# The second router of a two-layer gated block, computed by chunks inside the attention and the experts

### What does this kernel compute?

```python
x = x + tanh(g_xattn[1]) * L1_xattn(layernorm(x), ctx, ctx, mask, ...)   # 16 heads of depth 16
x = x + tanh(g_ffn[1]) * L1_ffn(layernorm(x), ...)

def L1_ffn(x, ...):
    shared = silu(x @ sh_up_w + sh_up_b) @ sh_down_w + sh_down_b
    scores = softmax(xf @ gate_w.T)                  # 8 experts
    topk_w, topk_i = top_k(scores, 2)
    topk_w = topk_w / (topk_w.sum(-1, keepdims=True) + 1e-20)
    comb = (one_hot(topk_i, 8) * topk_w[..., None]).sum(axis=1)
    ye = silu(xf @ up_w[e] + up_b[e]) @ down_w[e] + down_b[e]     # every e, hidden size 256
    return einsum('ned,ne->nd', ye, comb) + shared
```

### What was edited?

The router of the second layer becomes `ChunkRouter`, which serves one chunk of four batches. The first three chunks run as side jobs of the second attention: logits (RL) after the older pair is transposed, the VectorE stages at heads 1, 3, 5, 7, 9 of the next pair, then the transpose of the gates (RG); each chunk's gates are stored from there. The last chunk runs in the first chunk's steps of the experts. The experts stage has one block: each expert is loaded and split just before its first use, the shared expert first and in two halves. The logits are now made with tokens as rows, without a transpose. In the start of the second attention GpSimd's and ScalarE's preparatory work is reordered.

```diff
 def side_jobs1(batch, h, odd, pair):
...
+    if odd and h == 12 and routed_chunk(pair) is not None:
+        jobs.append(("RL", older, ()))
+    if not odd and h == 11 and routed_chunk(pair - 1) is not None:
+        jobs.append(("RG", batch - 3, ()))
+def routed_chunk(pair):
+    return pair // 2 - 1 if pair % 2 == 0 and 2 <= pair < PAIRS else None
...
 # attention1, SyncE
+                if (c := routed_chunk(pair - 2)) is not None:
+                    turn = plan.latest(name, pair, (0, 0), "RG")
+                    sp.wait_ge(job_dve, plan.count(turn, "dve"))
+                    sp.dma_start(dram["gates"][:, c * TC:(c + 1) * TC], gatesT[:, c * TC:(c + 1) * TC])\
+                        .then_inc(gates_out, 16)
 # attention1, TensorE
+                elif j.kind == "RL":
+                    turned_in = plan.latest(name, pair, j, "XT")
+                    pe.wait_ge(job_dve, plan.count(turned_in, "dve"))
+                    ins = route.logits(pe, b // BPC, bank)
+                elif j.kind == "RG":
+                    ins = route.turn_gates(pe, b // BPC, bank)
 # attention1, GpSimd
-            closing.root(pool, 0)
+            for b in range(CLOSED_FIRST):
+                closing.root(pool, b)
+            closing.gather(pool, CLOSED_FIRST)
             pool.wait_ge(mask_in, 16)
...
-            for b in range(1, CLOSED_FIRST):
-                closing.root(pool, b)
-            for b in range(CLOSED_FIRST, CLOSE_AHEAD + 1):
-                closing.gather(pool, b)
-            inputs.pad_values(pool, values_padded)
             inputs.pad_context(pool, 1)
-            inputs.spread_bv(pool)
-            inputs.split_low(pool, "o", w_low["o"])
...
                     split_low(1, 1)
-                    inputs.clear_keys(pool, keys_cleared)
+                    inputs.spread_bv(pool)
+                    for b in range(CLOSED_FIRST + 1, CLOSE_AHEAD + 1):
+                        closing.gather(pool, b)
                     for b in range(CLOSED_FIRST, CLOSE_AHEAD):
                         closing.root(pool, b)
+                    inputs.split_low(pool, "o", w_low["o"])
+                    inputs.pad_values(pool, values_padded)
+                    inputs.clear_keys(pool, keys_cleared)
...
 # attention1, ScalarE: in the prologue, then among the heads
-                            inputs.split_high(act, "o")
-                            split_high(1, 1)
-                        read(name, pair, j)
+                        read(name, pair, j)
+                        if j.kind == "K" and j.args == (DC - 1,) and j.batch == 0:
+                            split_high(1, 1)
+                            inputs.split_high(act, "o")
...
+                    if (local, h) == (1, 14) and routed_chunk(pair) is not None:
+                        asked = plan.latest(name, pair, (local, h), "RL")
+                        act.wait_ge(job_dve, plan.count(asked, "dve"))
+                        route.exponents(act)
 # attention1, VectorE; ROUTE_AT = (1, 3, 5, 7, 9)
+                if j.kind == "RL":
+                    ins = route.less_maximum(dve, b // BPC, bank)
+                elif j.kind == "RG":
+                    c = b // BPC
+                    ins = dve.tensor_copy(gatesT[:, c * TC:(c + 1) * TC], bank[0:E, 0:TC])
...
+                    if (local, h) == (1, 15) and (c := routed_chunk(pair)) is not None:
+                        route.stage(dve, c, 1)
+                    if local == 0 and h in ROUTE_AT and (c := routed_chunk(pair - 1)) is not None:
+                        route.stage(dve, c, 2 + ROUTE_AT.index(h))
...
-class Router:
+class ChunkRouter:
+    def logits(self, pe, c, bank):
+        for j in range(BPC):
+            at = slice((BPC * c + j) * S, (BPC * c + j + 1) * S)
+            for d in range(DC):
+                ins = three_pass(pe, bank[0:S, j * E:(j + 1) * E], [x[:, d, at] for x in self.t.xT],
+                                 [w[:, d, :] for w in self.t.router_w[1]], d == 0, d == DC - 1)
+        return ins
+    def turn_gates(self, pe, n, bank):
+        pe.wait_ge(self.ready, n + 1)
+        for j in range(BPC):
+            ins = pe.transpose(bank[0:E, j * S:(j + 1) * S], self.gates[:, j, :], self.t.ident[0:S, 0:S])
+        return ins
+    def less_maximum(self, dve, n, bank):
+        logit = bank[0:S, 0:BPC * E].rearrange("s (b e) -> s b e", e=E)
+        self.link(dve, dve.tensor_reduce(self.one[:], logit, AX.X, ALU.max), n, 1)
+        return dve.tensor_tensor(self.prob[:], logit, self.per_token(self.one, E), ALU.subtract)
+    def link(self, dve, ins, n, k):
+        ins.then_inc(self.chain, 1)
+        dve.wait_ge(self.chain, self.LINKS * n + k)
+    def stage(self, dve, n, k):
+        prob, top = self.prob, self.top
+        if k == 1:
+            dve.wait_ge(self.exp_done, n + 1)
+            self.link(dve, dve.tensor_reduce(self.one[:], prob[:], AX.X, ALU.add), n, 2)
+            self.link(dve, dve.reciprocal(self.inv[:], self.one[:]), n, 3)
+            self.link(dve, dve.tensor_tensor(prob[:], prob[:], self.per_token(self.inv, E), ALU.mult), n, 4)
...
 # experts1; the first block is gone; LOGITS_AT, READ_AT, EXP_AT, STAGES_AT, TURN_AT, COPY_AT = 2, 3, 4, 5, 13, 14
+        ON_POOL = (1, 2)
+            load(0)
+            load(1)
+            sp.dma_start(b2[:], dram["L1_ffn_down_b"]).then_inc(b2_in, 16)
+            sp.dma_start(gatesT[:, 0:LAST * TC], dram["gates"][:, 0:LAST * TC]).then_inc(gatesT_in, 16)
+            load_gates(0)
+            for i in range(2, 6):
+                load(i)
+            load_gates(1)
+            for i in range(6, NE):
+                load(i)
...
 # experts1, ScalarE
+                    if name == "first":
+                        if k == 0 and i + 3 < NE:
+                            high_of(i + 3)
+                        if s == EXP_AT:
+                            act.wait_ge(logits_read, 1)
+                            route.exponents(act)
...
+            for i in range(3):
+                high_of(i)
             walk(act, part)
 # experts1, VectorE
+                    if name == "first":
+                        if k == 0 and i + 2 < NE and i + 2 not in ON_POOL:
+                            low_of(i + 2)
+                        route_last(s)
...
+            low_of(0)
             walk(dve, part)
 # experts1, TensorE
+                if c == 0 and k == 0:
+                    pe.wait_ge(*((w_low["dve"], 1) if i == 0 else low_made(i)))
...
+                    if name == "first" and at == LOGITS_AT:
+                        route.logits(pe, LAST, o_ps).then_inc(logits_done, 1)
+                    if name == "first" and at == TURN_AT:
+                        route.turn_gates(pe, 0, o_ps).then_inc(gates_turned, 1)
```

More of the change, by code:

```diff
@@ L298, in __init__, with side_jobs0 @@
         self.pair, self.kind, self.batch, self.args, self.step = pair, kind, batch, args, step
-def side_jobs0(batch, h, odd):
+def side_jobs0(batch, h, odd, pair):
     nxt, prev, older = batch + 1, batch - 1, batch - 2
@@ L329, in side_jobs0, with side_jobs1 @@
     return jobs
-def side_jobs1(batch, h, odd):
+def side_jobs1(batch, h, odd, pair):
     after, nxt, prev, older = batch + 2, batch + 1, batch - 1, batch - 2
@@ L373, in _listed @@
                 for local in range(self.tail if pair == PAIRS else 2) for h in range(H)
-                for j in side_jobs(local, h, local == 1) if 0 <= 2 * pair + j[1] < B]
+                for j in side_jobs(local, h, local == 1, pair) if 0 <= 2 * pair + j[1] < B]
     def of(self, name, pair, where=None):
@@ L1210, in attention1 @@
     TURN_AFTER, VALUES_AFTER = 3, 4
[L1211 removed]
+    plan = Plan(side_jobs1, prologue, ("K", "Q", "V", "XT", "XC"), ("K", "Q", "RB", "OP", "XT", "XC", "RL", "RG"),
                 BANKS, 2)
@@ L1253, in attention1 @@
         inputs.use_bank(s_ps[SCORE_BANKS - 1])
+        route = ChunkRouter(nc, ctx, t, sem, "ra_")
+        gatesT = sb("gatesT", [E, (NTC - 1) * TC])
+        gates_out = sem("gates_stored")
         w_low = inputs.w_low
@@ L1346, in stack_queries @@
                         .then_inc(qx_in[local], 16)
-        SPLIT_AT = 12
+        SPLIT_AT, ROUTE_AT = 12, (1, 3, 5, 7, 9)
         n_pads = 4
@@ L1588, in part @@
                     split_low(1, 1)
-                    inputs.clear_keys(pool, keys_cleared)
+                    inputs.spread_bv(pool)
+                    for b in range(CLOSED_FIRST + 1, CLOSE_AHEAD + 1):
+                        closing.gather(pool, b)
                     for b in range(CLOSED_FIRST, CLOSE_AHEAD):
                         closing.root(pool, b)
+                    inputs.split_low(pool, "o", w_low["o"])
+                    inputs.pad_values(pool, values_padded)
+                    inputs.clear_keys(pool, keys_cleared)
+                    for k in range(4):
+                        pool.memset(probs[k][:, SC:KT * KR], 0.0).then_inc(pads, 1)
                     split_low(2, 0)
@@ L1717, in read @@
                     return
```

(231 more changed lines are left out.)

12 lines of the change are left out of this document (4 added, 8 removed).

### What did one profiled run look like?

How to read it: one execution, slowest core, us unless ns; L and a number is a source line. 1 busy time by engine, 2 the same in 40 slices (tenths; PEclk the granted TensorE clock), 3 DMA queues, 4 the chain that set the end, 5 groups by cost and what they waited for, 6 DMA issues and landing times. The chain is left out here.

```text
span 1564.4 us, 33909 instructions
## 1 busy us (share of the span) xinstructions
PE 1403.9 (90%) x12036; PEld 1263.0 (81%) x12036; DVE 977.6 (62%) x2334; ACT 903.6 (58%) x2315; POOL 497.9 (32%) x531
## 2 busy tenths in 40 slices
PE   1899999999999999994499999859999999669998
PEld 0778888888888888874399999848888988459997
DVE  6555666666666666663344544348888888466665
ACT  3455555555555555541489988648888888432222
POOL 5112322222222222233466656353333331220000
PEclk9999999999999999995699999969999999779999
DMA  5211111101111111000676666179898887231100
GB/s 168 99 37 38 42 38 41 34 23 40 43 43 42 43 42 43 4 9 6 229 268 226 229 241 237 47 149 165 157 169 170 158 150 116 75 132 43 53 12 22
DMA packets 100331, 151.85 MB, mean 97 GB/s; under 512 B 25942, under 2 KB 86942, under 8 KB 99878
## 3 DMA queue, kind: packets, MB, share of 16 engines
q1 hardware_dynamic: 94662, 142.40, 34.0%
q0 software_dynamic: 4096, 6.57, 1.6%
q10 hardware_dynamic: 1408, 0.72, 0.3%
HBM read 124.24 MB, written 41.91 MB: 106 GB/s over the span
## 5 line engine op out<-in xcount | busy, mean ns | idle before, releaser
L1007 ACT ACTIVATE a_probs<-a_ps_scores,a_minus_max 100x361 f32<-100x361 f32 x256 | 144.2, 563 | 186.4 <-DVE a_minus_max L1070 186.4
L1070 DVE TENSOR_REDUCE a_minus_max<-a_ps_scores 100x2 f32<-100x722 f32 x128 | 116.2, 908 | 107.1 <-PE a_ps_scores L885 106.2
L1626 ACT ACTIVATE a_probs<-a_ps_scores,a_minus_max 100x361 f32<-100x361 f32 x256 | 148.4, 580 | 31.8 <-DVE a_minus_max L1704 31.5
L1077 DVE COPY a_probsT<-a_ps_probsT 121x600 f32<-121x600 f32 x128 | 100.1, 782 | 96.0 <-PE a_ps_probsT L894 93.0
L1704 DVE TENSOR_REDUCE a_minus_max<-a_ps_scores 100x1 f32<-100x361 f32 x256 | 134.0, 526 | 35.2 <-PE a_ps_scores L1490 34.9
L894 PE MATMUL a_ps_probsT<-identity,a_probs 100*121 100x100 f32 x768 | 132.3, 282 | 0.7 <-DVE a_probsT L1077 0.6
L894 PEld LDWEIGHTS a_ps_probsT<-identity,a_probs 100*121 100x121 f32 x768 | 107.9, 186 | 25.0 <-issue 17.2
L103 PE MATMUL a_ps_ring<-a_ctxT_hi,a_wk_hi 128*128 128x362 f32 x320 | 119.0, 372 | 8.1 <-PEq L91 5.6
L1499 PE MATMUL a_ps_probsT<-identity,a_probs 100*121 100x100 f32 x768 | 120.2, 265 | 1.5 <-DVE a_probsT L1710 0.8
L1499 PEld LDWEIGHTS a_ps_probsT<-identity,a_probs 100*121 100x121 f32 x768 | 115.6, 185 | 5.4 <-issue 3.8
L103 PE MATMUL a_ps_ring<-a_wv_hi,a_ctxT_hi 128*121 128x512 f32 (+1 forms) x288 | 113.8, 395 | 2.1 <-ACT a_values L1653 2.1
(11 more groups left out here) (378 smaller groups left out, 4583.0 us busy)
## 6 DMA issues: line engine op xcount, KB each, us to landing
e_w_raw<-in_moe_w_dram SPq DMA_DIRECT2D x80, 512.0 KB, 6.5
a_keys_stacked<-keys_scratch SPq DMA_DIRECT2D x96, 181.0 KB
moe_x_scratch<-in_ctxT_dram SPq DMA_DIRECT2D x16, 1008.0 KB
a_ctx_raw<-in_ctxT_dram SPq DMA_DIRECT2D x33, 361.0 KB, 3.1
e_gate<-gates_scratch SPq DMA_DIRECT2D x4, 1600.0 KB, 7.1
keys_scratch<-a_kT_hi SPq DMA_DIRECT2D x16, 362.0 KB, 8.3
keys_scratch<-a_kT_lo SPq DMA_DIRECT2D x16, 362.0 KB, 8.9
e_x_rows<-moe_x_scratch SPq DMA_DIRECT2D x20, 256.0 KB, 2.8
```

The lines of the kernel that those rows point to most:

```text
L1007: act.activation(probs[h % 4][:, 0:SC], s_ps[h % 2][0:S, 0:SC], ACT.Exp, bias=minus_max[:, h % 4:h % 4 + 1], accum_out=row_sum[:, local, h ...
L1070: dve.tensor_reduce(minus_max[:, h % 4:h % 4 + 2], s_both[0:S, :, 0:SC], AX.X, ALU.max, negate=True).then_inc(neg_max, 1)
L1077: dve.tensor_copy(pT[h // 2 % 2][:], t_both[0:KR, :, 0:KT * S].rearrange("k a (t s) -> k a t s", s=S))\
L1626: act.activation(probs[h % 4][:, 0:SC], s_ps[score_bank(local, h)][0:S, 0:SC], ACT.Exp, bias=minus_max[:, h % 4:h % 4 + 1], accum_out=row_ ...
```

### How long did it take before?

| what | value |
|---|---|
| profiled execution, its own time | 1566.12 us |
| its span | 1564.4 us |
| TensorE matmul busy | 1403.9 us, 90% |
| VectorE busy | 977.6 us, 62% |
| ScalarE busy | 903.6 us, 58% |
| GpSimd busy | 497.9 us, 32% |

### What did the forecast say?

The prediction took the bound to be a 32 us seam before the experts with TensorE nearly idle. It summed 12 + 3 - 9 = 6 us faster: 1562 us, range 1551 to 1571.

### What happened to the run time?

The kernel needs nearly the same time, 0.45% more.

Both are medians of five runs. The changed kernel is slower: ratio to the kernel before 1.0045, 95% interval 1.0034 to 1.0056, 5 to 9 us. The profiled execution took 1575.7 us, with a span of 1573.9 us against 1564.4.

A forecast was written before the change was run, and what follows sets the result against it.

The forecast's parts named there:

- the seam: Between second attention and first expert matmul: 18 us won, less 3 for VectorE and 2.5 for TensorE work, leaving about 12 us.
- the attention's start: Before the second attention: reordered GpSimd work frees the second batch's root earlier; VectorE's norm waited 2.96 us; 3 us won.
- the 3 us a chunk: Router chunks in the second attention: 24 short matmuls and four transposes each on TensorE cost 3 us, 9 in all.
- The counter-case: In the attention, roughly 4 us a chunk of VectorE router work delays row maxima: about 1575 us; chance of slower 0.14.

### Why was the prediction wrong?

The prediction was 1562 us (its sum gives 1562.9), 6 us faster, as 12 us won at the seam before the experts, plus 3 us at the attention's start, less 9 us for the router inside the attention, 3 us for each of three chunks. The kernel took 1577.12 us, against 1569.15 before.

**The main cause.** The router's work inside the second attention costs 23.5 us, 7.8 a chunk: with that work left out and everything else of the change kept, the kernel took 1553.57 us. The step that failed is the 3 us a chunk: it counted TensorE's busy time, and put at nothing the waits, the clock and VectorE's stages. This term was 14.5 us too small, where the forecast missed by 15; the other two, 3 us too much at the start and 2 too little at the seam, nearly cancel.

**What the 23.5 us are.** Built up from the kernel with no router in the attention, the logits with the two VectorE operations that read them added 11.6 us (1565.17 us), the gate transposes with their copies 5.5 us more (1570.69 us), and VectorE's stages with the exponentials 6.4 us more (1577.12 us). From the other end, 20 of the 24 logits matmuls taken out of the change saved 10.5 us. The shares of the transposes and of the stages are rough: by the ratios to the kernel before, run beside each kernel, they are 7.2 and 4.4 us.

- The logits were priced as TensorE time. That price held: a matmul started every 0.09 us, 2.1 us a chunk. Missing were a wait of 0.7 us for the last transposed batch, and the clock: from the burst on TensorE ran at 1.2 GHz, projection matmuls starting every 0.21 us instead of 0.12, for 3.4 us with two of the chunks and 6.8 us with one. The batch with the longer stretch took 25.52 us and the same batch of the chunk before it 24.17, so 3.4 us at the lower clock cost an estimated 1.4 us. In the kernel with the logits alone each of the three stretches was 3.4 us: three times 2.1, 0.7 and 1.4 is an estimated 12.6 us, near the 11.6 measured. With the same matmuls six at a time in four places, TensorE stayed at 2.4 GHz behind them and the kernel took 1572.47 us, 4.6 us less.
- The gate transposes were counted as TensorE's busy time, which is 0.5 us a chunk. With no VectorE stage in it, their batch took 21.15 us instead of 19.04. An extra job in a ring of two banks moves every job behind it to the other bank. The transposes waited 0.76 us for ScalarE to read theirs, the query projection 0.60 us for VectorE, where neither had waited before. The 2.1 us arise between the jobs on either side of the transposes, which lie 3.51 us apart instead of 1.44: the two waits and the transposes' own time are most of it. The waits were not taken out by themselves.
- VectorE's stages were expected to hide. Their operations are busy for some 10 us in the three chunks and cost 6.4 us, or 4.4 by the ratios. How one can reach TensorE shows in the kernel with four logits matmuls a chunk: eight operations of a stage stood ahead of a row maximum, ScalarE waited 1.59 us for it and TensorE 0.90 us for ScalarE. Moving five of the six stages a chunk to heads where VectorE had had idle time gave 1575.01 us, ratio 1.0037 against 1.0045 with overlapping intervals, so where they should stand stays open.

The Trainium skill, page "TensorE: Matmul & The Clock Gate", section "LDWEIGHTS (loading the stationary operand)", gives a load's time as its columns over 1.2, in ns, whatever the contraction; by it 100 columns are an estimated 83 ns. The trace's 89 ns from one 8-column matmul to the next is close to that; the recorded duration of each load, 0.17 us, is not, as it overlaps the next load. The same page, section "A second HAM failure mode: psum-queue depth-cycling", tells of a kernel in which short idle times between groups of matmuls, as it cycles through PSUM banks, make the clock swing. The trace agrees in part: the wait of 0.7 us was there each time, but the clock fell only when the burst behind it was 24 matmuls, and stayed at full speed behind six or four.

**The counter-case** named in the prediction was VectorE's work not hiding, 21 us against 15 won, 1575 us. Its time was nearly right by luck and its mechanism about a quarter of it: VectorE's stages were 6.4 of 23.5 us, the logits and gate transposes with their waits, clock and copies 17.1.

**The seam** was right. The trace won 14.2 us in the experts, up to the first chunk's output, against 12 predicted. ScalarE's split of the third weight set, behind the first gate broadcast, came 15.2 us after the attention's last result (1394.72 against 1379.49), where the prediction had 14.7, and it held up the first activation, at 1397.08, as forecast.

**The attention's start** was wrong: 3 us were predicted and 0.1 lost. VectorE's norm did wait less for GpSimd, 0.74 us instead of 2.96, and the queries were sent out 2.0 us earlier. But from GpSimd's first operation to the first scores it took 36.3 us after and 36.2 before: the scores wait for the stacked queries to land, 3.30 us instead of 2.44. In the traces of the other kernels with this start it took 33.8 to 37.2 us, so a small gain is not excluded; 3 us are not shown.

### What carries over to other kernels?

Work moved off a serial stretch into a stage whose engines are 85 to 98% busy can cost more there than it saved: here 23.5 us, against the 16.4 us that the rest of the change won. Price a side job not by its matmuls' time alone but also by the buffer it takes from a short ring, by the job behind it that now waits for another reader, and by what a burst of short matmuls behind a wait does to the granted clock. Check it by leaving the moved work out once: that run shows what the move has to beat.

### What did the runs show of the hardware beyond that?

With a 0.7 us wait and then 24 matmuls of 8 columns in 2.1 us, the granted clock fell to 1.2 GHz in all three chunks of each of the four kernels that had this burst in the attention. Ten of these twelve falls began behind the burst and lasted 3.4 us; two began while it still ran and lasted 6.8 us. Six such matmuls at a time, with the same wait ahead of the last group, or four a chunk in place of the 24, left the clock at 2.4 GHz behind them. One fall of 3.4 us came without such a burst, in the kernel with four matmuls a chunk, 1.8 us after the end of a 0.90 us wait of TensorE for ScalarE.
